# Graph network kernel: layer 1 gathers one row per step into fixed places, weights four steps in place, and adds source scores on VectorE

### What does this kernel compute?

```python
h = (x @ W_proj).reshape(N, H, F)
s_src = jnp.sum(h * a_src, axis=-1)
s_trg = jnp.sum(h * a_trg, axis=-1)
e = jax.nn.leaky_relu(s_src[src] + s_trg[trg], negative_slope=0.2)
e = jnp.exp(e - jax.lax.stop_gradient(jnp.max(e)))
denom = jax.ops.segment_sum(e, trg, num_segments=N)[trg]
alpha = (e / (denom + EPS))[..., None]
out = jax.ops.segment_sum(h[src] * alpha, trg, num_segments=N)
...
```

### What does the change do?

GpSimd gathers once for every step (880) and not once for every tile (831); step n goes to place n modulo 64, so places are known when the program is written. `rows` takes over from `vals`: ScalarE writes the exponentials over the source scores of 16 steps in one instruction, and VectorE weights four steps in place in one instruction. The identity multiplication that added source scores on TensorE is gone; VectorE adds them from `rows`, and the mask in a second instruction. TensorE and `scale` no longer read tile numbers. A place is free again after `total` (`summed`), not after `scale`. The lags of `select`, `scale`, `total` and `add` go from 17, 21, 22, 24 to 18, 19, 25, 27, and the loops are unrolled over 64 steps instead of 16.

```diff
+STEPS_IDX = 64
...
+    def refill_steps(self, dve, at, idx, idx_made):
+
+        if at.k % U == 0 and not (isinstance(at.n, int) and not STEPS_IDX <= at.n + 2 * U < self.s.steps):
+            self.nc.vector.tensor_copy(idx[:, bass.ds((at.n + 2 * U) % STEPS_IDX, U)],
+                                       self.srcf[:, bass.ds(at.n + 2 * U, U)]).then_inc(idx_made, 1)
+
+    def gather_steps(self, pool, table, rows, idx, idx_made, used, gathered, issued):
+
+        R, N = rows.shape[1], len(gathered)
+
+        def gather(at):
+            if at.k % U == 0:
+                hold(pool, idx_made, at.uses(U) + 1)
+            hold(pool, used, at.n + 1 - R)
+            pool.sem_inc(issued, 1)
+            self.nc.gpsimd.indirect_dma_start(rows[:, at.k % R, :], None, table,
+                                              bass.IndirectOffsetOnAxis(idx[:, at.k:at.k + 1], 0))\
+                .then_inc(gathered[at.k // B % N], 16)
+        self.steps(pool, [(0, gather)], unit=STEPS_IDX)
...
-        Q, R = U, 64
...
+        Q, R = U, STEPS_IDX
...
-        gathered = [self.sem(f"ge_gathered{r}") for r in range(U)]
+        gathered = [self.sem(f"ge_gathered{r}") for r in range(R // B)]
         landed = [self.sem(f"ge_landed{h}") for h in range(G)]
...
-            idx = at.take([P, IDX], I32)
-            vals = at.take([P, U, 136])
+            idx = at.take([P, R], I32)
...
-                self.gather_tiles(pool, self.t_gat, rows, R, idx, q["idx"], q["scaled"], gathered, q["order"])
+                self.gather_steps(pool, self.t_gat, rows, idx, q["idx"], q["summed"], gathered, q["issued"])
...
-                def target(at, b, t):
-                    j, k = at.k // 8, at.k % 8
+                def target(at, b):
+                    j, k = at.k // 8 % 2, at.k % 8
                     hold(pe, q["selT"], at.n + 1)
                     if k == 0:
-                        hold(pe, q["logit"], at.turn * 2 + j - 1)
-                    e = psE[j][:, k * H:(k + 1) * H]
-                    nc.tensor.matmul(e, self.matrix(selT, at.k), self.strg[:, bass.ds(b, 1), :], start=True, stop=False)
-                    pe.wait_ge(q["order"], (t & TOP) + 1)
-                    nc.tensor.matmul(e, self.ident[:], rows[:, bass.ds(t % R, 1), D:D + H], start=False, stop=True)\
-                        .then_inc(q["target"], 1)
+                        hold(pe, q["logit"], at.uses(8) - 1)
+                    nc.tensor.matmul(psE[j][:, k * H:(k + 1) * H], self.matrix(selT, at.k),
+                                     self.strg[:, bass.ds(b, 1), :], start=True, stop=True).then_inc(q["target"], 1)
...
                 def total(at):
                     if at.k % B == 0:
                         hold(pe, q["sel"], at.n + B)
-                    hold(pe, q["scaled"], at.n + 1)
+                        hold(pe, q["scaled"], at.n + B)
                     hold(pe, q["added"], at.n + 1 - 4)
-                    nc.tensor.matmul(psO[at.k % 4][:, 0:D + H], self.matrix(sel, at.k), vals[:, at.k, :],
+                    nc.tensor.matmul(psO[at.k % 4][:, 0:D + H], self.matrix(sel, at.k), rows[:, at.k, :],
                                      start=True, stop=True).then_inc(q["summed"], 1)
-                self.steps(pe, [(0, target, self.blk, self.til), (2, turned), (3, spread), (22, total)])
+                self.steps(pe, [(0, target, self.blk), (2, turned), (3, spread), (25, total)], unit=R)
...
                 def weights(at):
-                    if at.k % B == 0:
-                        col = bass.ds(at.turn + 1, 1)
-                        if at.k == 0:
-                            hold(act, top["low"], at.turn + 3, go)
-                            nc.scalar.activation(cc[:, bass.ds(at.turn, 1)], self.low[:, bass.ds(at.turn, 1)], ACT.Exp,
-                                                 scale=-1.0, bias=self.low[:, col]).then_inc(q["cc"], 1)
-                        hold(act, q["summed"], at.n + B - U)
-                        act.sem_inc(q["passed"], 1)
-                        nc.scalar.activation(vals[:, at.k:at.k + B, D:D + H], lg[:, at.k:at.k + B, :], ACT.Exp,
+                    if at.k % Q == Q - 1:
+                        b = self.batch(at, Q)
+                        col = bass.ds(b + 1, 1)
+                        hold(act, top["low"], b + 3, go)
+                        nc.scalar.activation(cc[:, bass.ds(b, 1)], self.low[:, bass.ds(b, 1)], ACT.Exp,
+                                             scale=-1.0, bias=self.low[:, col]).then_inc(q["cc"], 1)
+                        nc.scalar.activation(rows[:, at.k - Q + 1:at.k + 1, D:D + H], lg[:], ACT.Exp,
                                              bias=self.low[:, col]).then_inc(q["exped"], 1)
-                self.steps(act, [(0, weights)])
+                self.steps(act, [(0, weights)], unit=R)
...
-                v.tensor_copy(idx[:], self.src[:, 0:IDX]).then_inc(q["idx"], IDX // U)
+                v.tensor_copy(idx[:], self.srcf[:, 0:R]).then_inc(q["idx"], R // U)
...
                 def front(at):
-                    self.refill(dve, at, idx, self.src, q["idx"], q["order"])
+                    self.refill_steps(dve, at, idx, q["idx"])
                     self.select_turned(dve, at, relrow, landed, selT, q["target"], q["selT"])
...
-                    if at.k % 8 == 7:
-                        n = at.turn * 2 + at.k // 8
-                        hold(dve, q["target"], at.n + 1)
-                        if at.k == 7:
-                            hold(dve, q["exped"], at.turn * 4)
-                        v.tensor_tensor(lg[:, at.k - 7:at.k + 1, :],
-                                        psE[at.k // 8][:, 0:8 * H].rearrange("p (s h) -> p s h", h=H),
-                                        self.spread(off[:, bass.ds(at.n - 7, 8)], H), ALU.add).then_inc(q["logit"], 1)
-                        if at.k == U - 1:
-                            hold(dve, q["logit"], at.turn * 2 + 2)
-                            v.scalar_tensor_tensor(lg[:], lg[:], 0.2, lg[:], ALU.mult, ALU.max).then_inc(q["leaky"], 1)
-                            hold(dve, q["leaky"], at.turn + 1)
-                            v.tensor_reduce(part[:], lg[:], AX.XY, ALU.max).then_inc(top["part"], 1)
+                    if at.k % 8 < 7:
+                        return
+                    half, k = at.k % Q // 8, at.k - 7
+                    hold(dve, q["target"], at.n + 1)
+                    for g in range(2):
+                        hold(dve, gathered[k // B + g], at.uses(R) * 64 + 64)
+                    if half == 0:
+                        hold(dve, q["exped"], self.batch(at, Q))
+                    now = lg[:, half * 8:half * 8 + 8, :]
+                    v.tensor_tensor(now, psE[at.k // 8 % 2][:, 0:8 * H].rearrange("p (s h) -> p s h", h=H),
+                                    rows[:, k:k + 8, D:D + H], ALU.add).then_inc(q["logit"], 1)
+                    hold(dve, q["logit"], at.uses(8) + 1)
+                    v.tensor_tensor(now, now, self.spread(off[:, bass.ds(at.n - 7, 8)], H), ALU.add)\
+                        .then_inc(q["masked"], 1)
+                    if half:
+                        b = self.batch(at, Q)
+                        hold(dve, q["masked"], at.uses(8) + 1)
+                        v.scalar_tensor_tensor(lg[:], lg[:], 0.2, lg[:], ALU.mult, ALU.max).then_inc(q["leaky"], 1)
+                        hold(dve, q["leaky"], b + 1)
+                        v.tensor_reduce(part[:], lg[:], AX.XY, ALU.max).then_inc(top["part"], 1)
 
...
-                def scale(at, t):
-                    if at.k % B == 0:
-                        hold(dve, q["exped"], at.uses(B) + 1)
-                    v.tensor_tensor(vals[:, at.k, 0:D].rearrange("p (h f) -> p h f", h=H),
-                                    rows[:, bass.ds(t % R, 1), 0:D].rearrange("p o (h f) -> p (o h) f", h=H),
-                                    vals[:, at.k, D:D + H].rearrange("p (h o) -> p h o", o=1).broadcast_to([P, H, F]),
-                                    ALU.mult).then_inc(q["scaled"], 1)
+                def scale(at):
+                    if at.k % B < B - 1:
+                        return
+                    k = at.k - B + 1
+                    hold(dve, q["exped"], self.batch(at, Q) + 1)
+                    vals = rows[:, k:k + B, 0:D].rearrange("p s (h f) -> p s h f", h=H)
+                    v.tensor_tensor(vals, vals, rows[:, k:k + B, D:D + H].rearrange("p s (h o) -> p s h o", o=1)
+                                    .broadcast_to([P, B, H, F]), ALU.mult).then_inc(q["scaled"], B)
...
-                self.steps(dve, [(0, front), (1, logit), (3, row), (4, low), (17, select), (21, scale, self.til),
-                                 (24, add, self.blk)], begin=(IDX - 2 * U) // U)
+                self.steps(dve, [(0, front), (1, logit), (3, row), (4, low), (18, select), (19, scale),
+                                 (27, add, self.blk)], unit=R)
```

(45 more changed lines are left out.)

### Where does the old version spend its time?

How to read it: one execution, slowest core, us unless ns; L and a number is a source line. 1 busy time by engine, 2 the same in 40 slices (tenths; PEclk the granted TensorE clock), 3 DMA queues, 4 the chain that set the end, 5 groups by cost and what they waited for, 6 DMA issues and landing times. The chain is left out here.

```text
span 7790.3 us, 142418 instructions
## 1 busy us (share of the span) xinstructions
PE 5180.1 (66%) x23150; PEld 4695.9 (60%) x23151; DVE 4284.1 (55%) x13580; ACT 1568.6 (20%) x3946; POOL 4708.7 (60%) x4221
## 2 busy tenths in 40 slices
PE   3999999747777655555554187777776666666664
PEld 2988888747777644444444143677775555555554
DVE  6555555565555511111111356666666777777777
ACT  3000000000000022222222054000000544444443
POOL 1766666257777688888888300677776555555452
PEclk9999999955555566656566598555555877777777
DMA  2333333135544366666666702434442433333332
GB/s 69 99 91 87 86 86 86 45 108 137 134 133 133 103 121 108 108 108 108 108 110 107 165 7 99 116 101 103 103 103 75 128 105 102 103 103 103 101 104 66
DMA packets 695311, 791.37 MB, mean 102 GB/s; under 512 B 105040, under 2 KB 463824, under 8 KB 695008
## 3 DMA queue, kind: packets, MB, share of 16 engines
q1 hardware_dynamic: 407344, 472.81, 21.1%
q0 software_dynamic: 233568, 284.24, 20.5%
q10 hardware_dynamic: 54096, 31.69, 1.5%
HBM read 661.46 MB, written 126.85 MB: 101 GB/s over the span
## 5 line engine op out<-in xcount | busy, mean ns | idle before, releaser
L1312 POOL DMA_INDIRECT t_out<-two_sums,aux x880 | 1368.1, 1555 | 301.2 <-issue 177.2
L687 POOL DMA_INDIRECT two_sums<-t_sent,two_sums x831 | 843.6, 1015 | 834.2 <-DVE two_sums L1800 553.9
L687 POOL DMA_INDIRECT aux<-t_rel,aux x831 | 840.9, 1012 | 788.7 <-DVE aux L1174 535.8
L687 POOL DMA_INDIRECT two_sums<-t_gat,two_sums x831 | 825.8, 994 | 582.8 <-DVE h_norm L966 246.5
L1354 PE MATMUL so_pe<-h_norm,aux 128*128 x1760 | 569.4, 426 | 813.0 <-DVE aux L722 813.0
L687 POOL DMA_INDIRECT aux<-t_h,aux x831 | 821.1, 988 | 432.6 <-DVE aux L1174 176.9
L1354 PEld LDWEIGHTS so_pe<-h_norm,aux 128*128 128x128 f32 x1760 | 468.3, 322 | 870.2 <-issue 870.2
L1149 PE MATMUL in_sum_p<-aux 128*128 x1760 | 687.1, 494 | 356.5 <-POOLq L686 303.9
L1149 PE MATMUL rel_sum_p<-aux 128*128 x1760 | 686.8, 494 | 144.0 <-POOLq L686 77.7
L1386 DVE COPY aux<-scatter_rows 128x4 int32 (+1 forms) x220 | 39.9, 182 | 1296.1 <-DMA t_out<-two_sums,aux 1296.1
L903 PE MATMUL ge_po<-h_norm 128*128 128x136 f32 x1760 | 703.9, 505 | 57.7 <-DVE h_norm L966 54.9
(11 more groups left out here) (287 smaller groups left out, 11247.6 us busy)
## 6 DMA issues: line engine op xcount, KB each, us to landing
two_sums<-t_relrow SPq DMA_DIRECT2D x660, 256.0 KB
two_sums<-t_srcrow SPq DMA_DIRECT2D x220, 256.0 KB
aux<-t_relrow SPq DMA_DIRECT2D x220, 256.0 KB
aux<-t_srcrow SPq DMA_DIRECT2D x220, 256.0 KB
h_norm<-in_edge_t SPq DMA_DIRECT2D x880, 64.0 KB, 2.4
two_sums<-t_out SPq DMA_DIRECT2D x16, 1700.0 KB, 8.2
t_rel<-aux SPq DMA_DIRECT2D x50, 448.0 KB, 2.5
t_out<-two_sums ACTq DMA_DIRECT2D x8, 1768.0 KB
```

The lines of the kernel that those rows point to most:

```text
L687: nc.gpsimd.indirect_dma_start(rows[:, r % R, :], None, table, bass.IndirectOffsetOnAxis(idx[:, r:r + 1], 0))\
L1312: nc.gpsimd.indirect_dma_start(self.t_out[r % TABLES], bass.IndirectOffsetOnAxis(idx[:, r:r + 1], 0), sums[:, r, :], None, compute_op=ALU. ...
```

### How long did it take before?

| | us |
|---|---|
| median of 3 runs | 7790.72 (7788.81 to 7792.4) |
| the profiled execution's own time | 7792.08 |
| its span in the profile | 7790.3 |

### Faster or slower?

New time over old: 0.977, so faster.

The kernel after took 7612.34 us (median of 4 runs, 7605.82 to 7613.44), the kernel before 7790.25 us beside it: 0.977 of the time, with a 95% interval of 0.9753 to 0.9787, or 177.9 us less. The prediction said 7615 us.

A forecast was written before the change was run, and what follows sets the result against it. The prediction took TensorE to bound the edge stage before and GpSimd after: 880 gathers at 1.30 us, 1144 us, plus some 35 us make 1179 instead of 1358 us, 179 less, 7612 us; it predicted 7615 us, 7560 to 7720.

The forecast's parts named there:

- TensorE set the pace before, at 1.53 us a step: Edge stage of layer 1, old kernel: TensorE the limit, 524 steps in 800 us, three matrix loads a step.
- the limit would move to GpSimd at 1.30 us a gather: Edge stage of layer 1 after the change: 880 gathers on GpSimd set the pace at 1.30 us each.
- 1144 forecast: Edge stage of layer 1: 880 gathers at 1.30 us take 1144 us.
- what follows them: End of the layer 1 edge stage: some 35 us for the last 27 steps of the pipeline.
- the estimate of about 1.0 us a step for TensorE and VectorE: Edge stage of layer 1: TensorE needs about 1.0 us a step, stalls included, and VectorE 1.0 us.
- VectorE's stops ahead of its weightings, 123.7 us of 800: Edge stage of layer 1, before L966: the 123.7 us lie where VectorE reads tile numbers, which it stops doing.
- the strongest way to a slower kernel: Edge stage of layer 1: TensorE and VectorE wait for each other at 1.6 us a step, 7853 us; slower 0.05.
- not 179: Edge stage of layer 1: 1179 us instead of 1358 us, 179 us less.

### Why was the prediction right, and where it was right by luck?

The main cause of the gain is the third of TensorE's three weight loads per step. With the identity multiplication alone left out, the old kernel fell from 7787.7 to 7629.0 us, 158.7 us beside the 177.9 us that the whole change brought, and its step (one pair of a tile and a block) from 1.53 to 1.34 us. With it alone put back into the new kernel, the time rose from 7612.3 to 7718.0 us, TensorE was busy for 721 of 750 us, and GpSimd waited again for places to come free. That TensorE set the pace before, at 1.53 us a step, and that this multiplication held it there, was right.

The forecast that the limit would move to GpSimd at 1.30 us a gather was right. The new kernel has a gather each 1.295 us, 0.992 us busy and never more than about 0.30 us between, and making TensorE and VectorE faster (block numbers fixed instead of read) moved the start of layer 2 from 1427.8 to 1447.4 us, so not forward at all. The gathers took 1137.7 us against 1144 forecast, what follows them 28.6 us against 35. The Trainium skill, GPSIMD Engine Reference, section Specifications, says that GpSimd shares its SBUF interfaces with VectorE and that they contend where an instruction of VectorE has two inputs in SBUF. In this trace, from 500 to 1250 us, the 145 gathers that began while VectorE ran one of its 128x512 instructions with two inputs in SBUF (the weighting of four steps, and the building of `sel`) took 1.13 us in the mean; the 347 that began while VectorE stood still or added a sum from PSUM took 0.95 us. So the trace agrees. Put down to this alone, the 0.047 us by which the mean gather (0.992 us) exceeds the median one (0.945 us) makes about 41 us over 880 gathers, an estimate.

The step that failed is the estimate of about 1.0 us a step for TensorE and VectorE. It took it that VectorE's stops ahead of its weightings, 123.7 us of 800, go away with the reading of tile numbers. They were such reads, 1.85 us for eight steps. But VectorE goes on reading block numbers for its additions, and this read, which took 0.60 us behind the other one before, took 1.85 us alone. VectorE still stood still for 2.0 us ahead of every eighth addition, 0.25 us a step. TensorE and VectorE together needed 1.28 us: with every second gather left out, the step only fell from 1.295 to 1.28 us and the time to 7587.5 us. With the block numbers fixed as well, the step fell to 1.02 us and the time to 7333.6 us, so 1.0 us is what the pair needs when VectorE reads no numbers.

That this miss did not show in the time was luck: 1.28 lies just under 1.295 us, so GpSimd and the loop of the two are limits 0.02 us apart. Had GpSimd not been there to hold the pace, the estimate would have been off by 0.28 us in each of 880 steps, 246 us.

What the prediction named as the strongest way to a slower kernel, TensorE and VectorE waiting for each other at 1.6 us a step, looked at the right pair at too high a price: they needed 1.28 us, and for the read of block numbers, not for the bursts of four and eight that it gave as the reason.

Weighting four steps in one instruction brings little where the kernel now stands: with the weighting alone put back to one step at a time, layer 2 started 11.5 us later. No run put the reading of tile numbers back. The rest of the change matters where TensorE holds the pace: the new kernel with the identity multiplication put back still starts layer 2 74.8 us ahead of the old one. The rows point to the wait of TensorE for weighted rows, 31.2 us of 800 in the old kernel and none in that run, about 52 us over 880 steps by estimate; which part of the change ended it was not separated by a run.

The total came out within 3 us by luck too, for two errors that cancel. The stage gained 191.7 us by the start of layer 2, not 179, and 13.1 us were given back in later stages with unchanged code. Such stages differ from kernel to kernel: the edge attention of layer 4 took 1580.6 to 1634.9 us in eight profiled kernels, the sum over relations 1068.9 to 1098.9 us. What decides this was not found.

### What carries over to other kernels?

When a change relieves the engine that sets the pace, work out the pace of each of the others and of the loop that two of them form, stops included; two limits can lie so close together that neither, relieved alone, moves the time. A stop that recurs every eighth instruction and is put down to an engine that had already finished points to a read into registers, so look for the period, and for the read itself in the trace. Taking one of two reads away need not save its price: here the one that was left took it over. Judge an edit by the boundary of its own stage as well as by the whole time, since untouched stages moved by up to 54 us here.

### What did the runs show of the hardware?

- In the stage of the change, a read of eight numbers into registers took TensorE 0.59 us, and VectorE 1.85 us where it stood alone or first and 0.60 us where it followed another one directly. On VectorE it made a stop of 2.0 us, which the list of waits puts down to the semaphore behind it; the stop went away when the numbers were not read. The Trainium skill, DMA: Bandwidth & Descriptors, section Latency and other measured facts, gives a floor of about 600 ns for a `tensor_load`; the reads of 0.59 and 0.60 us lie at it, the single read of VectorE at three times that.
- In the profiled executions of the two kernels with fixed blocks the granted clock of TensorE was 0.50 throughout the stage (the 1.2 GHz level), where the others had 1.00; it was low from the first slice of the span, ahead of the edited stage. The pace of TensorE hardly changed: 1.02 us for the four float32 passes of a step at 0.50, TensorE busy for 474 of 500 us, and 1.44 us for six passes at 1.00, busy for 721 of 750 us. Nor did the time follow the clock: seven executions of the kernel before had mean granted clocks from 0.61 to 0.783 and took 7787.0 to 7792.7 us.
- A gather of 128 rows cost GpSimd a median of 0.94 to 0.95 us in each stage shown, and 0.30 us more to the next one even where nothing had to be waited for; at that rate 880 of them take about 1090 us (880 times 1.24).
